# Linear attention on one core: per-head products that stream 65 columns instead of 128

## The diff under test

The three products of a head stream that head's own 65 columns, and write 65 columns of PSUM each at the same places as before. The helper that widened them is gone. Nothing else is touched.

```diff
-                    def wide(heads, hh):
-                        return heads.rearrange("p h c -> p (h c)")[:, hh * DV:hh * DV + P]
...
-                                    last = nc.tensor.matmul(ps[:, c:c + P], atT[:, hh, :], wide(v1[:, k], hh),
+                                    last = nc.tensor.matmul(ps[:, c:c + DV], atT[:, hh, :], v1[:, k, hh, :],
                                                             start=True, stop=t == 0)
                                     if t > 0:
-                                        last = nc.tensor.matmul(ps[:, c:c + P], qfT[:, hh, :], wide(state[:, k], hh),
+                                        last = nc.tensor.matmul(ps[:, c:c + DV], qfT[:, hh, :], state[:, k, hh, :],
                                                                 start=False, stop=True)
...
-                                    last = nc.tensor.matmul(ps[:, c:c + P], feat[:, k, 1, hh].rearrange("p g f -> p (g f)"),
-                                                            wide(v1[:, k], hh), start=True, stop=True)
+                                    last = nc.tensor.matmul(ps[:, c:c + DV], feat[:, k, 1, hh].rearrange("p g f -> p (g f)"),
+                                                            v1[:, k, hh, :], start=True, stop=True)
```

## The computation

```python
def _feature_map(t, K):
    f = jnp.einsum('hdf,bhld->bhlf', K, t)
    feats = jnp.concatenate([jax.nn.softmax(f, axis=-1), jax.nn.softmax(-f, axis=-1)], axis=-1)
    return jnp.maximum(feats, EPS)
q, k, v = _heads(x @ Wq), _heads(x @ Wk), _heads(x @ Wv)
qf, kf = _feature_map(q, Kq), _feature_map(k, Kk)
kv = jnp.cumsum(kf[:, :, :, None, :] * v[..., None], axis=2)
o = jnp.einsum('bhlf,bhldf->bhld', qf, kv)
z = jnp.einsum('bhlf,bhlf->bhl', qf, jnp.cumsum(kf, axis=2)) + EPS
y = (o / z[..., None]).transpose(0, 2, 1, 3).reshape(x.shape[0], x.shape[1], H * HD)
return y @ Wo
```

## Where the time went without the edit

| What | Value |
|---|---|
| Median time | 2182.42 us |
| Profiled execution | 2186.7 us, span 2185.0 us |
| TensorE matmuls busy, whole span | 1682.9 us (77%) |
| VectorE busy, whole span | 1489.1 us (68%) |
| Linear attention, 1100 to 2000 us | about 29 us a tile |
| TensorE / VectorE busy, 1500 to 1600 us | 86.88 / 84.77 us of 100 |
| Granted TensorE clock, 1500 to 1600 us | 0.98 |
| Granted TensorE clock, 930 to 1046 us | 0.50 |
| Granted clock, 1094 to 1096, 1096 to 1098, 1098 to 1100 us | 0.50, 0.57, 1.00 |
| L1184, L1187, L1197 matmuls | 193.9, 173.2, 127.7 us busy |

### One profiled run, no edit

The page is one execution under the profiler, slowest core; times in us unless marked ns, Lnnn a source line. Parts: engine busy times, 40 slices in busy tenths (PEclk is TensorE's granted clock), DMA queues, the critical chain, the costliest instruction groups (busy, mean ns, idle before and its releaser), DMA issues. The chain is left out here.

```text
span 2185.0 us, 28216 instructions
## 1 busy us (share of the span) xinstructions
PE 1682.9 (77%) x11077; PEld 1104.2 (51%) x11077; DVE 1489.1 (68%) x2323; ACT 829.4 (38%) x1410; POOL 533.3 (24%) x378
## 2 busy tenths in 40 slices
PE   2688877787787872753388988889889898899777
PEld 1233333333233321543177777777777777778522
DVE  3677678777867736321778888888888888887232
ACT  0154544445354560100244434444334444343222
POOL 4001100110010110474223333333333233332000
PEclk9799998999999995755699999999999999999877
DMA  2515202110310001454000000000000000000000
GB/s 84 126 40 161 44 15 77 29 22 15 82 41 19 1 1 33 106 121 99 5 5 11 11 11 10 6 11 11 11 11 6 11 11 11 6 1 1 4 19 19
DMA packets 91728, 71.41 MB, mean 33 GB/s; under 512 B 26545, under 2 KB 84274, under 8 KB 89298
## 3 DMA queue, kind: packets, MB, share of 16 engines
q1 hardware_dynamic: 85458, 64.43, 11.2%
q0 software_dynamic: 6144, 5.25, 1.6%
HBM read 45.17 MB, written 24.30 MB: 32 GB/s over the span
## 5 line engine op out<-in xcount | busy, mean ns | idle before, releaser
L527 ACT ACTIVATE probs<-psS 128x512 f32<-128x512 f32 (+3 forms) x768 | 346.2, 492 | 356.1 <-PE psS L442 351.4
L567 DVE TENSOR_REDUCE row_max<-psD 128x1 f32<-128x128 f32 (+7 forms) x512 | 367.6, 753 | 129.0 <-PE psD L362 123.4
L1054 POOL TENSOR_TENSOR feat<-feat,den 128x2048 f32<-128x2048 f32 x64 | 231.8, 3622 | 645.1 <-DVE den L1340 645.1
L361 PE MATMUL psD<-k_stack,q_stack 127*128 127x512 bf16 (+3 forms) x768 | 226.2, 352 | 95.3 <-DVE row_max L567 66.3
L333 POOL TENSOR_SCALAR_AFFINE_SELECT probs<-probs 128x512 f32<-128x512 f32 x128 | 85.1, 665 | 707.7 <-ACT probs L527 707.7
L442 PE MATMUL psS<-q_stack,k_stack 128*128 128x512 bf16 (+3 forms) x768 | 244.3, 344 | 13.5 <-ACT probs L527 10.8
L1184 PE MATMUL psD<-v,atT 128*128 128x128 f32 x1024 | 193.9, 281 | 49.6 <-DVEq L1332 46.8
L1184 PEld LDWEIGHTS psD<-v,atT 128*128 128x128 f32 x1024 | 154.6, 194 | 70.3 <-DVEq L1332 52.5
L1235 ACT ACTIVATE feat<-feat 128x2048 f32<-128x2048 f32 x64 | 122.4, 1913 | 147.2 <-DVEq L1333 146.9
L1187 PE MATMUL psD<-state,qfT 128*128 128x128 f32 x896 | 173.2, 275 | 0.0
L457 PE MATMUL psO<-probs,v_aug 128*32 128x512 f32 (+3 forms) x1536 | 170.7, 517 | 1.0 <-POOL probs L333 0.9
(11 more groups left out here) (193 smaller groups left out, 2771.1 us busy)
## 6 DMA issues: line engine op xcount, KB each, us to landing
q_stack<-q_parts SPq DMA_DIRECT2D x48, 192.0 KB
k_stack<-k_parts SPq DMA_DIRECT2D x48, 192.0 KB
y_sums<-xe SPq DMA_DIRECT2D x16, 512.0 KB, 5.9
rows<-y_sums SPq DMA_DIRECT2D x128, 64.0 KB, 1.9
q_parts<-parts SPq DMA_DIRECT2D x4, 768.0 KB, 3.7
k_parts<-parts SPq DMA_DIRECT2D x4, 768.0 KB, 3.5
x_rows<-xe SPq DMA_DIRECT2D x4, 768.0 KB, 4.0
wg<-in_L_ffn_w_gate SPq DMA_DIRECT2D x16, 192.0 KB, 2.6
```

What stands on the lines that cost most here:

```text
L361: nc.tensor.matmul(ps[:, k0:k1], q, k_stack[0:P - 1, hd, k0:k1], start=True, stop=k1 < w)
L527: nc.scalar.activation(probs[:, n % (LAG + 1), j, 0:w], psS[:, (S_.pos - 1) % 3, 0:w], ACT.Exp, scale=SCALE).then_inc(exp_done, 1)
L567: d_done(nc.vector.reduce_max(row_max[:, i:i + 1], ps[:, 0:(qt + 1) * P], AX))
L1054: nc.gpsimd.tensor_tensor(f, f, den[:, t % 2, s].unsqueeze(2).broadcast_to([P, 2 * H1, FD]), ALU.mult).then_inc(scaled, 1)
```

## Measured

Run time went up by 7.9%.

The kernel with 65-column products takes 2356.77 us (median of 4 runs, 2356.01 to 2357.52) against 2182.18 us before (4 runs): a ratio of the runs of 1.0787, 95% interval 1.075 to 1.0823, so it is 7.9% slower (the medians alone give 1.080). The difference, 174.6 us, is 5.5 us for each of the 32 tiles of the linear attention. The profiled execution has a span of 2355.8 us and a mean granted clock of 0.812, where the one before had 0.90.

A forecast was written before the change was run, and what follows sets the result against it. TensorE, busy about nine tenths, was taken to bound the linear attention. No direct saving and up to 9 us a tile (290 us) of clock loss, less waits and escaping tiles, gave 7.5 us a tile, 240 us: 2420 us, range 2176 to 2500.

The forecast's parts named there:

- Narrower streams save nothing directly: In the three per-head products: each is paced by its 128-column weight load, so 65 streamed columns directly save about nothing.
- The clock falls, and returns only in the projections: In the linear attention: the clock drops from 2.4 to 1.2 GHz in the narrow products, returning only in the projections behind.
- Two of the signs that the prediction gave: Ahead of the stage, 64-column streams stayed at 1.2 GHz from 994 to 998 us; the clock held through 3 us waits.
- The size, 7.5 us a tile or 240 us: Over the linear attention's tiles: likeliest added time after waits and escaping tiles, 7.5 us a tile, 240 us, giving 2420 us.
- The first two terms: Second half of the attention products (about 3.6 us) and the state products (3.84 us): both double at 1.2 GHz.
- The row that they cite: Earlier measurement of 16 records: 2.00 us at the full clock became 3.67 us at 1.2 GHz.
- The first term: Second half of the attention (output) products: doubles at 1.2 GHz, adding about 3.6 us a tile.
- The second: State products (the increment): double at 1.2 GHz, adding 3.84 us a tile.
- the three terms: Per tile: second half of attention products 3.6 us, state products 3.84 us, projections some 1.5 us; up to 9 us.
- that allowance: Per tile: VectorE waits taking up some loss and some tiles escaping lower up to 9 us to 7.5 us.
- A clock that holds through all this: Rival in the linear attention: the clock stays high, as through 3 us waits; 2180 us; within 1% got 0.25.
- A stream that sets the pace: Rival in per-head products: 5 us of stream leave each tile until VectorE binds; 2070 us; faster by over 1% got 0.08.

## Afterwards

### Why the prediction was right, and where its sizes were off

The main cause: the kernel became slower because TensorE's clock, which had stayed at 2.4 GHz in nearly all of the linear attention, fell to 1.2 GHz in 30 of the 32 tiles once the per-head products streamed 65 columns. Time at 1.2 GHz went from 17.1 us in 4 unbroken stretches (spells) to 464.2 us in 30. With 128 columns streamed again, 63 of them zeros, the kernel took 2187.01 us, ratio 1.0005 to before; with the 65-column products kept and only a wait of TensorE filled with unread 128-column products it took 2205.78 us, against 2356.77 us. A tile runs the output products (masked weights with values, and features with state) in two halves, then the products of the state's increment, then projections. The two tiles that kept the clock, the last two of the stage, are the only ones whose narrow products have no wait among them.

**Narrower streams save nothing directly: right.** The argument was that a 64-column product with 128 weight columns had taken as long as a 128-column one (2.00 and 2.02 us for 16 records). With only the products of the state's increment narrowed, their 32 records took 3.79 us at the full clock, 3.84 us with 128 columns. That the weight load sets the pace instead was argued, and no run changes it; a stretch of the trace before supports it. At 1.2 GHz, 8 records with 96 weight columns and 64 streamed took 1.22 us from start to start of the groups, 0.15 us each:

```profile
976.65 1.43 PE L878 MATMUL psS<-xsT,wg 128*96 128x64 f32 x8
977.87 1.49 PE L883 MATMUL psD<-xsT,wu 128*96 128x64 f32 x8
```

The 32 narrow increment records with 128 weight columns took 6.72 us from their start to the next group's, 0.21 us each, at the same clock. The Trainium skill, "TensorE: Matmul & The Clock Gate", section "LDWEIGHTS (loading the stationary operand)", says that a weight load lasts by its number of weight columns; the trace agrees in so far as the load record of the state products, 128 weight columns, stays at 192 ns in the mean beside 128 streamed columns (before) and beside 65 (with the wait filled).

**The clock falls, and returns only in the projections: right.** It fell behind the wait of 1.37 us between the halves of the output products, and the records after it ran 0.43 us a pair in place of 0.22 us, through the increment and into the projections. Two of the signs that the prediction gave were weaker than it said. From 994 to 998 us, where it saw only 64-column streams at 1.2 GHz, 8 of the records streamed 128 columns. And the clock had not simply held through waits of 3 us: behind the waits of 3.11 us in the first tiles of the four sequences it held at first in two (2.05 us for the 16 records behind the wait) and was low for part of them in the other two (3.51 and 2.57 us), and all four tiles have a spell at 1.2 GHz.

**The size, 7.5 us a tile or 240 us: too large; measured 5.5 us a tile, 175 us.** Two neighbouring tiles took 35.13 and 36.78 us where a tile took 30.08 us before. From the start of one group to that of the next:

| Part of the tile | Forecast, added | Measured, added |
|---|---|---|
| Second half of the output products (3.67 us before) | 3.6 us | 2.15 and 3.04 us |
| From its end to the projections (5.03 us before) | 3.84 us | 1.90 and 1.91 us |
| First group of projections (1.82 us before) | 1.5 us | 1.00 and 1.69 us |

The first two terms counted a product at 1.2 GHz as twice as long. The row that they cite has 3.67 against 2.00 us, 1.8 times, and so it came out: 6.92 against 3.84 us for the increment, 3.08 us more and not 3.84. The first term was also too large where the clock fell only after part of that half, 1.2 us in for the first of the two tiles and 0.2 us in for the second. The second was the most mis-sized: waits stood in that stretch, 0.36 us ahead of the increment and 0.56 us behind it, and both are gone.

Over the whole stage, TensorE's busy time rose by 196.3 us (838.69 to 1035.00 us), 6.1 us a tile where the three terms add up to 9, and its idle time fell by 24.3 us, 0.8 us a tile, as it waited less for VectorE, whose busy time hardly changed (1489.1 and 1463.0 us over the whole run) while TensorE slowed. The idle time ahead of the increment went from 15.8 to 4.4 us, that ahead of these projections from 15.9 to 0.8 us. The prediction took 1.5 us a tile off for waits and for tiles that escape; the waits came to 0.8 us, and two tiles of 32 escaped. So that allowance was about right, and it was the terms that were too large.

**The rivals.** A clock that holds through all this (2180 us) did not happen. A stream that sets the pace (2070 us) is excluded by the 3.79 us above.

### What to carry to other kernels

Before trimming the columns of a matmul, look whether the stream or the weight load paces it: if a product of the same weight size with fewer columns already takes as long, the trim saves nothing, and the surplus columns may be what holds the clock. Read the granted clock beside the busy share. TensorE was busier after the change (93.27 against 86.88 us of the 100 us from 1500 us on) and did less, at 0.76 against 0.98. In this kernel surplus columns, even zeros, cost nothing and kept the clock, and unread wide products in a known wait gave most of the loss back. Look also at where a wait falls: 96 narrow records in one piece kept the clock here, and the same records with a wait of 1.37 us among them lost it.

### What the runs showed of the hardware that was not expected

TensorE's clock went by more than the engine's busy share, and by where it stood already. After the change, in the 14 us from 1647 us on, TensorE was busy for 13.90 us, nearly all of it with 65-column streams, and had a clock of 0.51; in the last tile but one of the stage, in the 11 us from 2180 us on, it ran the same products for 10.72 us at a clock of 1.00. So these streams held a high clock and did not restore a low one within that time. The Trainium skill, "TensorE: Matmul & The Clock Gate", section "What's actually happening", says that the clock gate goes by how busy the engine has recently been. The busy share that the profile shows does not bear that out here: it rose from 86.88 to 93.27 us of 100 while the clock fell from 0.98 to 0.76, and the measurement decides.

The columns' contents made no difference: with zeros for the surplus 63 the clock was 0.99 and the time that of before.

Parts of the change didn't add up: against 2185.19 us for the kernel before in the same series, narrowing the increment alone cost 8 us, narrowing the output products alone 76 us, and both 172 us. A loss through the clock can't be split between lines by their share of the work.
